# Context products placed around and between the halves of the last key/value tile, with VectorE's and ScalarE's orders changed to match

**Profile.** How to read it: one execution, slowest core, us unless ns; L and a number is a source line. 1 busy time by engine, 2 the same in 40 slices (tenths; PEclk the granted TensorE clock), 3 DMA queues, 4 the chain that set the end, 5 groups by cost and what they waited for, 6 DMA issues and landing times.

```text
span 72.4 us, 1629 instructions; the slowest of 8 cores (71.3 to 72.4 us)
## 1 busy us (share of the span) xinstructions
PE 60.4 (83%) x635; PEld 50.4 (70%) x635; DVE 46.8 (65%) x128; ACT 32.6 (45%) x64; POOL 29.4 (41%) x47
## 2 busy tenths in 40 slices
PE   0799369799999998999989999999999799995000
PEld 0796156798899976878767997999997374874000
DVE  0087089665973322666799376699899793598950
ACT  3360043050797802645093061099984803059600
POOL 5443107378000495000307212956975599003300
PEclk9999999999999999999999999999999999999955
DMA  0768999400000000000000000000000000000274
GB/s 1 242 78 170 321 377 368 183 2 0 9 0 0 0 9 0 5 0 0 0 0 9 0 0 0 0 0 0 0 9 0 5 0 9 0 0 0 115 276 188
DMA packets 2167, 4.30 MB, mean 59 GB/s; under 512 B 368, under 2 KB 368, under 8 KB 2160
## 3 DMA queue, kind: packets, MB, share of 16 engines
q1 hardware_dynamic: 1872, 3.93, 17.2%
q10 hardware_dynamic: 288, 0.27, 1.1%
HBM read 3.15 MB, written 1.05 MB: 58 GB/s over the span
## 4 chain that ended last, share of the span: by engine, by line
PE 63%; DVE 14%; DMA 10%; issue 3%; ACT 2%; DVEq 1%; SPq 1%; POOL 1%; ACTq 0%
PE psum L474 16%; DMA w<-w_kv 10%; PE psum L302 8%; PE psum L417 6%; DVE gn_raw L576 5%; PE psum L367 5%; PE psum L495 4%; PE psum L255 4%; PE psum L450 3%; PE psum L393 3%; PE psum L463 3%; PE psum L374 3%; PE psum L330 2%; DVE result L852 2%; PE psum L499 2%
## 5 line engine op out<-in xcount | busy, mean ns | idle before, releaser
L1032 POOL TENSOR_TENSOR gn_rstd<-gn_var,half_neg 128x1 f32<-128x1 f32 x6 | 3.3, 558 | 17.1 <-DVE gn_var L604 11.6
L474 PE MATMUL psum<-w_hi,yn_hi 128*128 128x256 f32 x32 | 9.2, 288 | 0.0
L474 PE MATMUL psum<-w_lo,yn_hi 128*128 128x256 f32 x32 | 9.0, 282 | 0.0
L474 PE MATMUL psum<-w_hi,yn_lo 128*128 128x256 f32 x32 | 9.0, 280 | 0.0
L1079 POOL TENSOR_SCALAR xs<-ys,out_base 128x512 f32<-128x512 f32 x4 | 6.8, 1698 | 2.9 <-issue 2.9
L1069 POOL TENSOR_TENSOR w_lo<-w,w_hi 128x768 fp32r<-128x768 f32 x2 | 3.6, 1816 | 6.2 <-ACT w_hi L912 6.2
L474 PEld LDWEIGHTS psum<-w_hi,yn_hi 128*128 128x128 f32 x32 | 6.0, 187 | 0.1
L474 PEld LDWEIGHTS psum<-w_hi,yn_lo 128*128 128x128 f32 x32 | 6.1, 190 | 0.0
L474 PEld LDWEIGHTS psum<-w_lo,yn_hi 128*128 128x128 f32 x32 | 6.0, 188 | 0.1
L576 DVE BATCH_NORM_STATS2 gn_raw<-psum 128x6 f32<-128x512 f32 x7 | 4.9, 695 | 1.7 <-PE psum L417 0.9
L576 DVE BATCH_NORM_STATS2 gn_raw<-xs 128x6 f32<-128x512 f32 x4 | 2.7, 688 | 3.9 <-DMA xs<-x 3.9
(11 more groups left out here) (156 smaller groups left out, 172.8 us busy)
## 6 DMA issues: line engine op xcount, KB each, us to landing
xs<-x SPq DMA_DIRECT2D x4, 256.0 KB, 5.6
w<-w_qkv SPq DMA_DIRECT2D x1, 768.0 KB, 9.8
out<-result SPq DMA_DIRECT2D x3, 256.0 KB, 2.3
w<-w_kv SPq DMA_DIRECT2D x2, 256.0 KB, 7.8
w0q<-w_q SPq DMA_DIRECT2D x1, 256.0 KB, 8.2
p<-w_proj SPq DMA_DIRECT2D x1, 256.0 KB, 8.4
wo<-w_out SPq DMA_DIRECT2D x1, 256.0 KB, 9.6
out<-result ACTq DMA_DIRECT2D x1, 256.0 KB, 2.3
```

The lines of the kernel that those rows point to most:

```text
L474: mm = pe.matmul(kv_bank(g, t), lhsT=y_part[:, c, tile(t)], rhs=w_part[:, c, g * KV:(g + 1) * KV], start=c == 0 and t % 2 == 0 and y_part ...
L1032: pool.tensor_tensor(gn_rstd[:, s, c:c + 1], gn_var[:, s, c:c + 1], half_neg[:, :], ALU.pow).then_inc(gn_rstd_ready[s][c], 1)
```

**Timings so far.**

| | us |
|---|---|
| median of 3 runs | 74.86 |
| lowest, highest | 74.43, 75.3 |
| the profiled execution's own time | 74.35 |
| its span, slowest core (all cores 71.3 to 72.4) | 72.4 |
| TensorE busy | 60.4 (83%) |
| VectorE busy | 46.8 (65%) |
| ScalarE busy | 32.6 (45%) |
| GpSimd busy | 29.4 (41%) |

**Computes.**

```python
xn = group_norm(x, gn1_w, gn1_b)                       # 8 groups
q, k, v = split(einsum('bchw,oc->bohw', xn, w_qkv))    # 8 heads of 32
q = softmax(q, over all pixels)
k = softmax(k, over the 32 channels of a head)
ctx = einsum('bhdn,bhen->bhde', k, v)
out = einsum('bhde,bhdn->bhen', ctx, q)
out = einsum('bchw,oc->bohw', out, w_out) + b_out
return x + group_norm(out, gn2_w, gn2_b)
```

**Change tried.** On TensorE the second context unit of group 0 stands between the two halves of the last tile, where it stood behind the tile; the first unit of group 1 comes behind `ctx_out(0)`, where it stood ahead of it. The last two context units of group 1 come one `o_high` later, and `ctx_out(1)` comes two matmuls later. VectorE does the last unit's shift ahead of the sum of the unit before. ScalarE does `context_out(0)` and `n_high(0)` around the exponential of the last but one unit, and both last v copies behind the last exponential. No arithmetic is added or removed.

```diff
-            def o_high(h, j, g):
-                for q_part in (q1_hi, q1_lo):
+            def o_high(h, j, g, q_parts=(q1_hi, q1_lo)):
+                for q_part in q_parts:
                     pe.matmul(o_bank(h, j), lhsT=n_hi[:, g, tile(h)], rhs=q_part[:, g, chunk(j)], start=g == 0 and q_part is q1_hi, stop=False)
...
                 for t in range(t0, t0 + n):
-                    if u == last and t == t0 + n - 1:
-                        context(0, range(1))
                     for c in range(CH):
+                        if u == last and t == t0 + n - 1:
+                            context(0, range(c, c + 1))
                         mm = kv(1, t, c)
                 mm.then_inc(kv_mm, 1)
-            context(0, range(1, A_UNITS))
-            context(1, range(A_UNITS, last - 2))
             ctx_out(0)
-            context(1, range(last - 2, last - 1))
+            context(1, range(A_UNITS, last - 1))
...
             for h, j in o_blocks[:2]:
                 o(h, j, 0)
+            o_high(*o_blocks[2], 0)
             context(1, range(last - 1, last + 1))
-            o_high(*o_blocks[2], 0)
+            o_low(*o_blocks[2], 0)
+            o_high(*o_blocks[3], 0, (q1_hi,))
             ctx_out(1)
-            o_low(*o_blocks[2], 0)
-            o(*o_blocks[3], 0)
+            o_high(*o_blocks[3], 0, (q1_lo,))
+            o_low(*o_blocks[3], 0)
...
-            for u in range(A_UNITS, len(UNITS)):
+            for u in range(A_UNITS, last):
                 k1_maximum(u)
                 k1_total(u - 1)
                 k1_shift(u)
                 k1_reciprocal(u - 1)
+            k1_maximum(last)
+            k1_shift(last)
+            k1_total(last - 1)
+            k1_reciprocal(last - 1)
...
-            for u in range(A_UNITS, len(UNITS)):
-                if u == len(UNITS) - 2:
-                    context_out(0)
-                if u == len(UNITS) - 1:
-                    n_high(0)
+            for u in range(A_UNITS, len(UNITS) - 2):
                 k1_exponential(u)
                 v1_out(u)
+            context_out(0)
+            k1_exponential(len(UNITS) - 2)
+            n_high(0)
+            k1_exponential(len(UNITS) - 1)
+            v1_out(len(UNITS) - 2)
+            v1_out(len(UNITS) - 1)
             context_out(1)
             n_high(1)
```

**Forecast.** TensorE was taken to bound the kernel, except for one hole around group 0's context copy and rounding. 0.2 us gained less 0.1 us given back made 0.1 us, forecasting 74.75 us, range 74.1 to 75.4 us.

**Outcome.** The kernel now needs 1.6% more time.

| | before | after |
|---|---|---|
| median, us | 74.65 (4 runs) | 75.75 (4 runs) |
| lowest, highest, us | 74.23, 75.3 | 75.46, 76.26 |
| ratio, 95% interval | | 1.0163 (1.0106 to 1.022) |
| span of the slowest core in the profiled execution, us | 72.4 (core 0) | 73.5 (core 3) |

Every ratio here is taken from the runs of each kernel that lie within about 1.5% of its own fastest, so a kernel with more runs, and by that a faster fastest one, is judged by faster runs.

The account below looks back on a forecast made before the run.

Parts of the forecast that it names:

- 0.2 gained less 0.1 given back: Whole kernel: output blocks start 0.2 us earlier, new waiting behind group 1's product costs 0.1 us, leaving 0.1 us gained.
- the range: Whole kernel's time: 74.1 to 75.4 us around 74.75 us, with chance 0.90 of a result within 1%.
- The start of the output blocks: TensorE, group 0: half a tile behind the context fills its copy's wait; weights product, rounding and blocks start 0.2 us earlier.
- The first wait for the rest of group 0's product: First o_low, group 0: no wait counted; last half tile 0.4 to 0.5 us later, made up by shifting ahead of the sum.
- The last unit's product: VectorE, last unit: done by about 58.9 us (58.94 before), its context moved to about 59.5 us, so no wait.
- Group 1's hand-over: Output blocks, group 1: two matmuls (about 0.5 us) cover rounding 0.47 and rest 0.48 us plus hand-overs; 0.1 us new waiting.

**Why the prediction was wrong.**

**What was measured, and its main cause.** The first comparison gave 75.75 us against 74.65, 1.6% slower (1.0106 to 1.022). On the slowest core of the two profiled executions the last result came 0.97 us later. Of that, 0.75 us stood ahead of the first moved instruction and 0.21 us in the changed stretch, from the first moved context product to the first output statistics. The main cause of the 1.6% is thus the head, all that runs ahead of that stretch, on whichever core was slowest: from the first matmul of the first k product to the first of v, it took 4.54 us instead of 3.70, with the granted clock at 0.50 for some 3 us. TensorE had idled 1.52 us there, waiting for late input; that this idling lowered the clock is not shown, as the slowest core before idled 1.70 us and kept 1.00. The loss of 1.6% didn't come back as an effect of the change: the same changed kernel run twice more, 12 and 13 times, gave 1.0077 (1.0037 to 1.0117) and 1.0072 (1.003 to 1.0115), with medians of 75.1 and 75.23 us, and the unchanged kernel against itself gave 1.0037 and 0.9981. Without two runs above 78 us, the mean of 25 repeats of the changed kernel is 75.22 us and that of 80 runs of the unchanged one 75.15. That the change played no part in the slow heads of the first comparison is inferred from this. Why all four of its runs were slow stays open: only 7 of the 25 repeats reached 75.46 us, the fastest of the four, so plain scatter makes four in a row unlikely, and slow heads, 4.3 us or more, were traced only in kernels with the change or a part of it (10 of 40 cores, against none of 24).

**The steps that failed.** The sum "0.2 gained less 0.1 given back" had the wrong sign: it put 0.1 us on the waits for group 1's product, where 0.26 us were measured, and nothing on the first wait for the rest of group 0's product, where 0.15 us were measured. And the range, taken from three runs, put too little on the scatter of the code ahead of the change, where 0.75 of the 0.97 us arose.

**What the change itself does: it costs 0.2 us.** In three traces of each kernel the changed stretch had 8.66, 8.63 and 8.61 us before and 8.87, 8.85 and 8.81 us after, in the mean of the cores. That is 0.21 us, 0.3% of the time. The means of whole runs differ by 0.07 us and the mean spans of all cores by 0.12 us, which the scatter doesn't tell from 0.2. The ratios of the repeats say 0.7%, 0.5 us, which neither the traces nor the means bear out.

**The start of the output blocks: right.** In the change, three matmuls of the last key/value tile stand between the last context product of group 0 and the product with the output weights. The forecast was that half a tile behind the context hides the wait for its copy, pays about 0.18 us to resume once more, and lets the product with the weights start 0.2 us earlier. It started 1.87 us into the stretch instead of 2.08, without a wait, and the first output block 3.10 instead of 3.31. Twice three kv matmuls with a context between took 0.55 + 0.55 us, against 0.90 us for six in a row: 0.20 us for the extra switch there and back. The Trainium skill says in "TensorEngine Tiling (Array Packing)", section "Key Properties", that changing the tiling mode drains TensorE; this trace agrees in that going from 128x128 to 128x32 products and back costs about 0.2 us beyond the work.

**The first wait for the rest of group 0's product: left out, and wrong.** The prediction took it that shifting ahead of the sum makes up for the tile that ends later, and counted the earlier rounding as an earlier start of all that follows. But the first `o_low` needs VectorE's rest as well. The tile ended 0.59 us later in the stretch (1.95 instead of 1.36), where the prediction had 0.4 to 0.5. The maximum of the last unit could start only 0.22 us after VectorE was free, because it waits for the tile's second half, and the rest of group 0's product stands behind it. So the rest began 3.34 us into the stretch, where it had begun at 3.35, while the rounding ended at 3.06 instead of 3.26 us: 0.28 us (58.17 - 57.89) between the two instead of 0.09. In the kernel after, VectorE's timeline, core 3, whose stretch begins at 54.83:

```profile
56.81 0.42 DVE L771 TENSOR_REDUCE k_max<-psum 128x8 f32<-128x256 f32 x1 [0.22 <-PE psum L474]
57.27 0.42 DVE L776 TENSOR_TENSOR k_sub<-psum,k_max 128x256 f32<-128x256 f32 x1
57.61 0.41 DVE L782 TENSOR_REDUCE k_sum<-k_exp 128x8 f32<-128x256 f32 x1
58.05 0.20 DVE L787 RECIPROCAL k_rsum<-k_sum 128x8 f32<-128x8 f32 x1
58.17 0.44 DVE L795 SCALAR_TENSOR_TENSOR n_lo<-psum,q_rsum,n_hi 128x256 fp32r<-128x256 f32 x1
...
59.22 0.68 DVE L822 TENSOR_TENSOR k<-k_exp,k_rsum 128x256 f32<-128x256 f32 x1
```

and in the kernel before, core 0, whose stretch begins at 54.08:

```profile
57.43 0.48 DVE L795 SCALAR_TENSOR_TENSOR n_lo<-psum,q_rsum,n_hi 128x256 fp32r<-128x256 f32 x1
```

TensorE lost 0.15 us there: `o_low` started 0.40 us behind its neighbour instead of 0.25, and of the 0.21 us gained about 0.05 were left by the second output block (4.18 instead of 4.23 us into the stretch).

**The last unit's product: wrong in time, right in effect.** The prediction had VectorE's multiply of the last unit done at about the old time. It was done 5.07 us into the stretch instead of 4.86 (59.90 - 54.83, 58.94 - 54.08), because the multiply took 0.68 instead of 0.42 us; it began no later than before (4.39 against 4.44 us), so the order on VectorE did make up for the later tile there. The whole change hides this, as it reads the product later. With the output blocks put back in their old order it showed: the context held TensorE 0.11 us longer, and the stretch was 8.68 us, no better than before.

**Group 1's hand-over: the mechanism right, the size wrong.** The prediction put 0.1 us on leaving two matmuls between group 1's product and the blocks that need it. It measured 0.26 us: with the new order of the output blocks alone in the kernel before, the stretch went from 8.66 to 8.92 us. The prediction named the rounding and the rest, of 0.47 and 0.48 us, but didn't work its 0.1 us out of them. TensorE waited 0.10 us ahead of the block for the rounding, the first matmul after that wait held its place for 0.33 instead of 0.23 us, and the `o_low` that needs the rest held its place for 0.30 instead of 0.23 us. That `o_low` started on time, 0.10 us after the rest was done; what held it is not shown.

Sum: -0.21 + 0.15 + 0.26 = 0.20 us slower, where the prediction had -0.2 + 0.1. With the predicted 0.1 us for group 1 the sum would still be 0.04 us slower, so the 0.15 us that were left out take most of the gain and the 0.26 us turn it into a loss.

**The range: too narrow for four runs of eight cores.** The forecast range ran from 74.1 to 75.4 us with 0.90 on a result within 1%. The medians of the two longer comparisons, 75.1 and 75.23 us, lie in it, the 75.75 us of four runs doesn't. The three runs of before, 0.9 us apart, were taken for the width of the scatter; 80 runs of that kernel, two above 78 us left out, span 73.86 to 76.54 us. That the medians of the repeats fall in the range is in part luck, as the sum behind it had the wrong sign.

**What to carry to other kernels.**

Cut two traces at instructions that both have before you explain a difference: here three quarters of it stood ahead of the first instruction that was moved, and the part that was the change's own agreed to 0.03 us in three pairs of traces (0.20 to 0.22 us), while whole runs scattered by more than 2 us. When a producer is moved towards its consumer, count every hand-over between them and the slower first matmul after a wait. Work placed into one wait delays everything that needed its end, so look at the next engine's queue before booking the gain.

**What the runs showed of the hardware that wasn't expected.**

- The same matmuls of L255 ran at half pace on four cores of one execution. On two of them (cores 3 and 4) the records show a mean granted clock of 0.57 from 9 to 13 us. On the other two (5 and 7) they show 1.00, though four matmuls took 2.07 and 2.08 us there too, where 1.19 us is usual; what held those is not told by the trace. In the kernel before, core 0 had idled 1.70 us just ahead of these matmuls and kept 1.00. The slowest core of the kernel without the new order of the output blocks shows, in another execution, the same two slices of 5, so the dip is not a matter of that one execution. The Trainium skill says in "TensorE: Matmul & The Clock Gate", section "What's actually happening", that the array's clock is held down by default and released by activity; the drop to 0.50 after an idle stretch on core 3 agrees with it, the pace of cores 5 and 7 is not shown to.
- VectorE's multiply of the last unit took 0.42 us in the kernel before and in the kernel with the new order of the output blocks alone, and 0.68 us in the changed kernel and in the kernel without the new order of the output blocks, within 0.01 us on all 64 traced cores. GpSimd was in one of its `y_base` additions on all of them. The multiply began 0.28 to 0.29 us after the start of that addition where it took 0.68 us, and 0.53 to 0.55 us after it where it took 0.42 us. The cause wasn't tried.
- Some cores of every kernel, changed or not, take 0.1 to 0.2 us more for the last context product of group 1 (0.66 instead of 0.46 us on core 7 before). It moves single traces by as much as the change does, so only means over the cores were compared.
